# A decoder kernel on one core: in both cross-attentions, the score matmuls of a step in one block and the value matmuls in one block

**Profiler page.** The page is one execution under the profiler, slowest core; times in us unless marked ns, Lnnn a source line. Parts: engine busy times, 40 slices in busy tenths (PEclk is TensorE's granted clock), DMA queues, the critical chain, the costliest instruction groups (busy, mean ns, idle before and its releaser), DMA issues.

```text
span 1106.1 us, 21564 instructions
## 1 busy us (share of the span) xinstructions
PE 893.8 (81%) x7168; PEld 562.5 (51%) x7168; DVE 637.1 (58%) x1901; ACT 426.1 (39%) x1113; POOL 326.4 (30%) x495
## 2 busy tenths in 40 slices
PE   2899899779999978750776266676999799999998
PEld 1566666646555545430443143343555456666665
DVE  4788887555566428980333476675555345554554
ACT  1344444305555632210223022233888633333333
POOL 2000002144556411776001777643455300000000
PEclk9999999869999989975998566666999989999999
DMA  4000000014110400000575733310111000000000
GB/s 142 1 1 1 1 0 1 1 45 144 33 31 27 128 1 14 28 5 17 171 228 168 189 64 60 57 29 19 41 40 40 6 1 11 10 9 9 9 9 20
DMA packets 51300, 50.18 MB, mean 45 GB/s; under 512 B 8369, under 2 KB 47831, under 8 KB 51218
## 3 DMA queue, kind: packets, MB, share of 16 engines
q1 hardware_dynamic: 45074, 39.45, 11.7%
q0 software_dynamic: 6144, 9.67, 4.7%
HBM read 40.48 MB, written 15.73 MB: 51 GB/s over the span
## 4 chain that ended last, share of the span: by engine, by line
PE 29%; issue 13%; POOL 6%; DVE 4%; ACT 1%; DVEq 0%; DMA 0%; POOLq 0%
PE bank L1698 11%; PE bank L1710 6%; PE bank L725 5%; POOL g_y L1646 4%; PE bank L1006 3%; PE bank L1025 2%; PE bank L1687 1%; POOL rstd L438 1%; POOL xp_dram L1342 1%; PE bank L1729 1%; DVE bn L427 1%; ACT c_e L829 0%; DVE x_sb L1608 0%; POOL f_rstd L1663 0%; PE bank L1722 0%
## 5 line engine op out<-in xcount | busy, mean ns | idle before, releaser
L829 ACT ACTIVATE c_e<-bank 128x512 f32<-128x512 f32 x256 | 131.8, 601 | 83.4 <-PE bank L776 62.8
L1698 PE MATMUL bank<-wgu,h_all 128*128 128x512 f32 (+1 forms) x320 | 139.5, 559 | 0.0
L873 DVE TENSOR_REDUCE c_max<-bank 128x2 f32<-128x512 f32 x128 | 83.0, 682 | 60.9 <-PE bank L751 60.9
L438 POOL TENSOR_TENSOR rstd<-moments,minus_half 128x1 f32<-128x1 f32 x80 | 48.0, 600 | 206.1 <-DVE moments L432 205.6
L1802 DVE SCALAR_TENSOR_TENSOR m_sig<-bank,l_p,m_sig 128x128 f32<-128x128 f32 x144 | 44.6, 347 | 97.6 <-ACT m_sig L1757 97.6
L1646 POOL DMA_INDIRECT g_y<-y_dram,m_slot x64 | 66.0, 1031 | 101.4 <-issue 99.2
L1757 ACT ACTIVATE m_sig<-bank,l_p 128x128 f32<-128x128 f32 x144 | 45.8, 364 | 101.5 <-PE bank L1698 101.5
L1342 POOL DMA_INDIRECT xp_dram<-h_all,m_slot x64 | 63.1, 986 | 55.0 <-issue 53.9
L1710 PE MATMUL bank<-wdn,h_all 128*128 128x256 f32 x288 | 74.7, 379 | 0.0
L1698 PEld LDWEIGHTS bank<-wgu,h_all 128*128 128x128 f32 x320 | 55.4, 193 | 33.9 <-issue 31.9
L725 PE MATMUL bank<-c_e,c_vT 128*32 128x256 f32 x1024 | 68.5, 385 | 4.7 <-DVE c_att L861 4.5
(11 more groups left out here) (232 smaller groups left out, 1909.7 us busy)
## 6 DMA issues: line engine op xcount, KB each, us to landing
wgu<-in_W_gu SPq DMA_DIRECT2D x32, 256.0 KB, 3.0
c_ctx<-in_context SPq DMA_DIRECT2D x32, 128.0 KB, 2.2
c_vT_in<-in_contextT SPq DMA_DIRECT2D x32, 128.0 KB, 2.2
wdn<-in_W_down SPq DMA_DIRECT2D x32, 128.0 KB, 3.2
xp_dram<-g_y SPq DMA_DIRECT2D x5, 512.0 KB
d_x<-xp_dram SPq DMA_DIRECT2D x32, 80.0 KB, 2.7
y_dram<-d_y SPq DMA_DIRECT2D x32, 80.0 KB, 2.1
x_sb<-in_x SPq DMA_DIRECT2D x4, 512.0 KB, 6.7
```

Source lines behind the costliest of these rows:

```text
L438: nc.gpsimd.tensor_tensor(rstd[:, bass.ds(b, 1)], moments[:, b, 1:2], minus_half[:, 0:1], ALU.pow).then_inc(ready or rstd_ready, 1)
L829: nc.scalar.activation(c_e[:, b % 2, par, j, :], bank[:, banks[j], :], ACT.Exp, scale=scale).then_inc(cross["e_ready"], 1)
L873: nc.vector.tensor_reduce(c_max[:, t % 2, par, :, at:at + 1], bank[:, ring0(t, 8 * par + j), :].rearrange("p (a m) -> p a m", a=2), AX.X, ...
L1698: mm = nc.tensor.matmul(bank[:, 2 + par, 0:w], l_hT[:, (u - 2) % HBUF, t, :], wgu[:, 2 * i:2 * i + len(pair_experts(i)), t, :], start=(t = ...
```

**Timings so far.**

| | us |
|---|---|
| median of the runs | 1116.91 (1116.53 to 1121.21) |
| profiled execution, its span | 1108.27, 1106.1 |
| first cross-attention, 245 to 394 us: TensorE busy | 143.36 of 149.00 |
| second cross-attention, 766 to 890 us: TensorE busy | 116.13 of 124.00 |
| one step of the first, from a `scores_T` block to the next of its kind (333.36 to 342.98) | 9.62 |
| a value block (8 matmuls) until the next value block starts (348.25 to 349.14) | 0.89 |
| a value block until a score block starts (344.04 to 345.04) | 1.00 |
| a score block until the other kind of score block starts (341.07 to 342.04) | 0.97 |
| a score block until a value block starts (347.17 to 348.25) | 1.08 |

**Reference program.**

```python
# first
qk = jnp.einsum('bdm,bdn->bmn', qh, kh) * scale
sm = jax.nn.softmax(qk, axis=-1)
ret = jnp.einsum('bmn,bcn->bcm', sm, vh)
# second
qn = _l2norm(qh, axis=-2)
kn = _l2norm(kh, axis=-2)
qk = ALPHA * jnp.einsum('bhdq,bhdk->bhqk', qn, kn)
sm = jax.nn.softmax(qk, axis=-1)
out = jnp.einsum('bhqk,bhdk->bhdq', sm, vh)
...
x = x + _L0_xattn_ref(_layernorm(x, axis=-1), ctx_2048, ctx_2048)
...
x = x + _L1_xattn_ref(_layernorm(x, axis=-1), ctx_2048, ctx_2048)
```

**Patch.** On TensorE, the first cross-attention issues `scores(t, 0)`, `scores_T(t, 0)`, `scores(t, 1)` and `scores_T(t, 1)` one after the other, and then the four value blocks. In the second, both `scores_T` blocks come first, then the sums of squares, then the four value blocks; there the ring slots are numbered anew (`4 * par + j`, the sums of squares in slot 8), and with them the waits for the bank. The ring of the first is as it was, with its waits. What the other engines compute, and in which order, is as before.

```diff
@@ cross0_tensor, step t
                     scores(t, 0)
                 if 2 <= t < NB + 2:
                     scores_T(t, 0)
+                if t < NB:
+                    scores(t, 1)
+                if 2 <= t < NB + 2:
+                    scores_T(t, 1)
                 if t >= 3:
...
                     weigh(pe, t - 3, 0, 0, 0)
-                if t < NB:
-                    scores(t, 1)
-                if t >= 3:
                     weigh(pe, t - 3, 0, 1, 0)
-                if 2 <= t < NB + 2:
-                    scores_T(t, 1)
-                if t >= 3:
                     pe.wait_ge(S["e_ready"], HX * (t - 3) + 8)
                     weigh(pe, t - 3, 1, 0, 0)
                     weigh(pe, t - 3, 1, 1, 0).then_inc(S["pv_done"], 1)
@@ cross1_tensor, scores_T
-                            if par == 0 and j < 2:
-                                if b:
-                                    pe.wait_ge(S["e_ready"], HX * (c - 1) + 3 + j)
-                            elif par == 0 and j == 2:
+                            if par == 0 and b:
+                                pe.wait_ge(S["e_ready"], HX * (c - 1) + 3 + j)
+                            elif par == 1 and j < 2 and b:
+                                pe.wait_ge(S["e_ready"], HX * (c - 1) + 7 + j)
+                            elif par == 1 and j == 2:
                                 pe.wait_ge(S["ss_ready"], min(t, NB))
-                            elif par == 0:
-                                if b:
-                                    pe.wait_ge(S["e_ready"], HX * (c - 1) + 5)
-                            elif j < 2:
-                                if b:
-                                    pe.wait_ge(S["e_ready"], HX * (c - 1) + 7 + j)
-                            else:
-                                pe.wait_ge(S["e_ready"], HX * c + 1 + j - 2)
+                            elif par == 1 and j == 3:
+                                pe.wait_ge(S["e_ready"], HX * c + 1)
                         mm = nc.tensor.matmul(
-                            bank[:, ring1(t, 5 * par + j), half * D:half * D + D],
+                            bank[:, ring1(t, 4 * par + j), half * D:half * D + D],
...
@@ cross1_tensor, step t
                 if 2 <= t < NB + 2:
                     scores_T(t, 0)
+                if 2 <= t < NB + 2:
+                    scores_T(t, 1)
                 if t < NB:
                     pe.wait_ge(S["sq_ready"], t + 1)
-                    if t >= 3:
-                        pe.wait_ge(S["e_ready"], HX * (NB + t - 3) + 6)
-                    nc.tensor.matmul(bank[:, ring1(t, 4), :], table("group_ones"), c_sq[:, :],
+                    if t >= 2:
+                        pe.wait_ge(S["e_ready"], HX * (NB + t - 2) + 2)
+                    nc.tensor.matmul(bank[:, ring1(t, 8), :], table("group_ones"), c_sq[:, :],
                                      start=True, stop=True).then_inc(S["ss_in_psum"], 1)
...
                     weigh(pe, t - 3, 0, 0, 4)
                     weigh(pe, t - 3, 0, 1, 4)
-                if 2 <= t < NB + 2:
-                    scores_T(t, 1)
-                if t >= 3:
                     pe.wait_ge(S["e_ready"], HX * (NB + t - 3) + 8)
```

More of the change, by code:

```diff
@@ L1057, in cross1_scalar @@
                     for par in range(2):
-                        exps(act, t - 2, NB + t - 2, [ring1(t, 5 * par + j) for j in range(4)], par, 5.0)
+                        exps(act, t - 2, NB + t - 2, [ring1(t, 4 * par + j) for j in range(4)], par, 5.0)
         def cross1_vector(dve, done, rdone):
@@ L1084, in cross1_vector @@
                     await_count(dve, S["unit_ready"], 3 * t)
-                    nc.vector.tensor_scalar(c_ss[:, :], bank[:, ring1(t, 4), :], 1e-24, None,
+                    nc.vector.tensor_scalar(c_ss[:, :], bank[:, ring1(t, 8), :], 1e-24, None,
                                             ALU.max).then_inc(S["ss_ready"], 1)
```

**Outcome.** The kernel now needs 3.0% more time.

| | before | after |
|---|---|---|
| median of the runs, us | 1116.72 | 1151.45 |
| ratio, 95% interval | | 1.0304 (1.0265 to 1.0343) |
| profiled execution, its span, us | 1108.27, 1106.1 | 1151.47, 1149.3 |
| first cross-attention, us | 176.2 | 196.4 |
| second cross-attention, us | 130.2 | 146.6 |

A forecast was written before the change was run, and what follows sets the result against it. TensorE was taken to bound both cross-attentions; 15 steps each at +1.1 and +1.4 us, fewer switches included, gave +17 and +21, in sum +38 us, about 1155 us, range 1135 to 1172.

The forecast's parts named there:

- The waits in the first: First cross-attention: scores(t, 1) and scores_T(t, 1) wait for maxima, score part ends near +6.5; +1.1 us a step, +17 us.
- The wait in the second: Second cross-attention: fourth matmul of scores_T(t, 1) waits for the first exponential, ready at +2.5; +1.4 us a step, +21 us.
- What fewer switches give back: TensorE: four switches fewer per step of the first cross-attention give back 0.4 us, two fewer in the second 0.2.
- The number of steps: Both cross-attentions: the growth per step was counted over some 15 steps each, +17 and +21 us, +38 us in sum.
- The way to the other side: Both cross-attentions: other engines run ahead, stalls vanish, switches leave 9 us, 1108 us; faster 5%, within 0.5% 4%.

**Why the prediction was right.**

The main cause: the scores go through a ring of seven PSUM banks, and a step writes 17 of them in the first cross-attention and nine in the second. In the old order, that of the kernel before, value blocks stood between the score blocks, and VectorE and ScalarE emptied banks while they ran. In the new order, with all score blocks in a row, TensorE comes to its used banks before they are read, and waits with the value blocks, which need none of these banks, still behind it. This made a step of the first 10.78 us instead of 9.62 and one of the second 8.25 instead of 6.93; over 13 full steps that is 15.1 and 17.2 us. It is shown by easing the wait in both orders alike. With the scores of every fourth head left out in the second, so that a step writes seven banks and none twice, a step took 6.58 us in the new order and 6.93 in the old. With maxima over 64 of 256 keys and exponentials over 128 of 512 columns in the first, it took 8.92 and 9.18.

**The waits in the first.** It was forecast that the third matmul of `scores(t, 1)` would wait for the fourth maximum until +4.0 us, that the fifth maximum would come near +5.4, and that the score part would end near +6.5. Measured were +4.0 (weight loads go on at 354.47, start 350.44), +5.5 (355.24 and 0.69 us), and +6.61. The step was to grow by 1.1 us and grew by 1.16. So the mechanism was right, down to the banks and their readers.

**The wait in the second.** The fourth matmul of `scores_T(t, 1)` was to wait for an exponential that is ready at +2.5 us, the block to end near +3.6, and the step to grow by 1.4 us. It went on at +2.55, ended at +3.60, and the step grew by 1.32.

**What fewer switches give back.** A switch is the passage from row-tiled score matmuls to column-tiled value matmuls or back. Forecast was 0.4 us for four switches fewer in a step of the first and 0.2 for two in one of the second. With the wait gone the second gained 0.35 us. The first gained 0.26 with waits left in both orders, and about 0.5 by the intervals of its blocks without them. So this term was somewhat too small in the second and about right in the first, and the waits cost several times as much. The Trainium skill, page TensorEngine Tiling (Array Packing), section Tiling Modes, says that a change of tiling mode, unlike a change of tile, drains the engine. The trace of the kernel before agrees in that a switch costs time, and prices it: a value block before a score block took 1.00 us, before another value block 0.89 (344.04 to 345.04, 348.25 to 349.14). The same page of the Trainium skill, section Performance Considerations, warns that tiling speeds up TensorE and not the emptying of PSUM. The trace agrees here too: TensorE waited for readers that took about 0.6 us (VectorE) and 0.5 us (ScalarE) a bank, and these waits decided.

**The number of steps.** The sum took 15 steps for each and made 17 and 21 us. By the stages the two changes cost 20.2 and 16.4. The full steady steps number 13: 13 x 1.16 = 15.1 and 13 x 1.32 = 17.2 us. In the first the end was not forecast at all: its last two batches took 6.4 us more, while its first steps took 0.8 us less. Of the 6.4 us about 3.1 belong to the same kind of bank wait, which the sum could have counted, and 3.3 to a lower granted clock. That two steps too many and the missing end nearly cancelled, so that 38 us forecast stand beside about 35 measured, is luck; the steps alone give 32 us.

**The way to the other side.** The strongest way to a kernel not slower was that the other engines run ahead until the waits vanish. It did not happen: the maxima and exponentials that free the banks are made from scores of the same step. In the first, VectorE had idled 4.20 us and ScalarE 1.65 us for those scores, so neither could start earlier. In the second, ScalarE came to its first exponential late because four other activations stood before it (822.72 to 824.50); whether another order on ScalarE would free the bank in time was not tried. Only with less to read, or fewer banks to fill, did the new order win.

**What to carry to other kernels.**

Work that needs no buffer of a ring is worth more between the producers that do than behind them; before putting like blocks together, count the buffers that the joined block takes and find the one that it meets twice, and look up when its reader ends. A saving per switch (here 0.1 us) is small beside one wait for an engine that reads 0.5 to 0.7 us for each bank. When one reader that a producer waits for is made faster, look for the next before calling the rest unexplained: here the maxima hid the exponentials.

**What was not expected of the hardware.**

**TensorE's timeline hides part of a wait.** In the new order with maxima over 64 keys the score part took 5.44 us (350.92 to 356.36), 1.4 more than its blocks alone, with no idle time shown between matmuls, since their recorded ends are modelled; only the weight loads showed waits, 0.34, 0.18, 0.20 and 0.20 us. So a busy share is no sign that all is well: in the kernel after, TensorE is busy for 126.87 of the 133 us from 260 to 393.

**The clock fell in the last two batches.** Windows of the kernel after (stretch, length, busy time of each engine, granted clock, DMA share, GB/s):

```profile
393.00:396.00 3.00, 2.39 (x24) 1.38 (x20) 0.42 (x1) 2.22 (x5) 1.67 (x2) 1.00 1.05 349
396.00:399.00 3.00, 2.80 (x16) 1.63 (x16) 0.77 (x3) 1.84 (x5) 1.27 (x4) 0.73 1.03 330
399.00:402.00 3.00, 3.00 (x42) 1.58 (x44) 0.00 (x0) 1.35 (x3) 0.00 (x0) 0.70 0.06 19
...
408.00:411.00 3.00, 3.00 (x32) 1.39 (x36) 0.00 (x0) 1.58 (x4) 0.00 (x0) 0.50 0.02 5
```

and of the kernel before, the same batches:

```profile
382.00:385.00 3.00, 3.00 (x57) 1.66 (x49) 0.77 (x3) 1.74 (x5) 1.30 (x4) 1.00 1.09 364
...
388.00:391.00 3.00, 3.00 (x55) 1.84 (x51) 0.77 (x3) 1.58 (x4) 1.45 (x4) 1.00 0.04 8
```

A clock of 0.50 is the 1.2 GHz level, 1.00 the 2.4 GHz level. Before the two falls TensorE had waited for exponentials, 0.77 us and 1.16 us by its timeline. These waits alone do not bring the fall. The new order with maxima over 64 keys has both of them, and its granted clock stayed at 1.00 from 380 to 400 us (its list of waits, then its window):

```profile
PE bank L777 <- ACT c_e L828: 1.9, 2, 1.2
...
380.00:400.00 20.00, 16.53 (x240) 9.83 (x242) 3.58 (x12) 10.64 (x22) 5.88 (x11) 1.00 0.30 98
```

What else brought it stays open.

In the kernel after, two value blocks at the lower level, from 407.92 and 409.63, took 1.71 and 1.57 us to the next instead of 0.89 and 0.86. The stretch from the last transposes' end to the next stage's first transposes took 28.5 us (393.56 to 422.07) against 22.1 (379.57 to 401.68). With the first cross-attention's change alone the fall is there too, at the same batches (windows of 3 us at 0.75, 0.68 and 0.50); with the second's alone the mean from 379 to 398 us is 1.00. With the waits and without the fall, in the new order with maxima over 64 keys, it took 25.2 us (379.77 to 405.01), and no maxima are taken in these batches. So of the 6.4 us about 3.1 belong to the order and its waits and 3.3 to the clock.
